# Values for four quads at once, first norm in place with statistics on VectorE, one context buffer, and a new order of all engines

## The diff under test

- The values (probabilities times V) are made for four quads of heads at once: `values(g, b)` is called twice per group with 16 matmuls, where `values(g, pair)` was called four times with 8. The probabilities have five buffers instead of three.
- The first norm takes its statistics from `bn_stats` and `bn_aggr` on VectorE instead of two ScalarE passes per sequence, and writes its result in place, into `x_in`; the tile `xn` is gone.
- The context has one buffer instead of two, so its load waits for the transposes of the group before.
- The depth is 9, and the order of stages is another one on every queue and in the ring of PSUM banks.

```diff
-DEPTH = 8
+DEPTH = 9
-PR_BUFS = 3
+PR_BUFS = 5
-        c_in = sb("c_in", [P, 2, BATCHES, D])
-        sum1 = sb("sum1", [P, BATCHES])
-        squares1 = sb("squares1", [P, BATCHES])
+        c_in = sb("c_in", [P, BATCHES, D])
+        stats = sb("stats", [P, BATCHES, 6])
+        mv = sb("mv", [P, BATCHES, 2])
-        xn = sb("xn", [P, BATCHES, D])
...
-        XNT, GU3, GU4, CT, GU5, QP, DN, HT0, HT1, OT0, KP, OT1, XQT, VP, HT2, AT, GU0, GU1, OP, GU2 = range(20)
+        GU4, CT, DN, GU5, QP, HT0, OT0, KP, OT1, XQT, HT1, HT2, VP, AT, GU0, OP, GU1, GU2, XNT, GU3 = range(20)
...
             def load_x(g):
-                wait_from(sp, xn_ready, 2 * (g - 1))
+                wait_from(sp, xnT_ps, g - 1)
             def load_c(g):
-                wait_from(sp, cT_ps, g - 1)
-                sp.dma_start(c_in[:, g % 2], c_g[g]).then_inc(ctx_loaded[g % 2], 16)
+                wait_from(sp, cT_ps, g)
+                sp.dma_start(c_in[:], c_g[g]).then_inc(ctx_loaded, 16)
...
+            def scale_and_shift(g, aggregated, steps, mean_var, var, minus, rs, sh, applied):
+
+                pool.wait_ge(aggregated, 4 * g + 4)
+                nc.gpsimd.tensor_scalar(var[:], mean_var[:, :, 1], LN_EPS, None, ALU.add).then_inc(steps, 1)
+                nc.gpsimd.tensor_tensor(minus[:], mean_var[:, :, 0], minus_one[:], ALU.mult).then_inc(steps, 1)
+                wait_from(pool, applied, 2 * g)
+                pool.wait_ge(steps, 4 * g + 2)
+                nc.gpsimd.tensor_tensor(rs[:], var[:], minus_half[:], ALU.pow).then_inc(steps, 1)
+                pool.wait_ge(steps, 4 * g + 3)
+                nc.gpsimd.tensor_tensor(sh[:], minus[:], rs[:], ALU.mult).then_inc(steps, 1)
...
+            def statistics(src, st, steps, g):
+                wait_from(dve, steps, 4 * g)
+                for b in range(BATCHES):
+                    dve.bn_stats(st[:, b], src[:, b]).then_inc(steps, 1)
+
+            def aggregate(st, mean_var, steps, scaled, g):
+                dve.wait_ge(steps, 4 * g + 2)
+                wait_from(dve, scaled, 4 * g)
+                for b in range(BATCHES):
+                    dve.bn_aggr(mean_var[:, b], st[:, b]).then_inc(steps, 1)
...
-            def values(g, pair):
-                b = pair // 2
-                pe.wait_ge(p_ready, 8 * g + 2 * pair + 2)
-                if pair == 0:
+            def values(g, b):
+                pe.wait_ge(p_ready, 8 * g + 4 * b + 4)
+                if b == 0:
                     wait_from(pe, oT_ready, 2 * g)
                     pe.wait_ge(mT_ready, 2 * g + 2)
-                if pair == 2:
+                else:
                     pe.wait_ge(oT_ready, 2 * g + 1)
                     if g + 1 < GROUPS:
                         pe.wait_ge(mT_ready, 2 * g + 3)
-                for q in (2 * pair, 2 * pair + 1):
-                    q4 = q % 4
+                for q4 in range(4):
                     for i in range(4):
...
-                transposes(xn, XNT).then_inc(xnT_ps, 1)
+                transposes(x_in[:, g % 2], XNT).then_inc(xnT_ps, 1)
```

More of the change, by code:

```diff
@@ L147, in flamingo_block @@
         x_loaded = [sem(f"x_loaded{i}") for i in range(2)]
-        ctx_loaded = [sem(f"ctx_loaded{i}") for i in range(2)]
+        ctx_loaded = sem("ctx_loaded")
         ln1 = sem("ln1")
@@ L220, in group @@
             return g if 0 <= g < GROUPS else None
[L223 to L242, removed]
-        XNT, GU3, GU4, CT, GU5, QP, DN, HT0, HT1, OT0, KP, OT1, XQT, VP, HT2, AT, GU0, GU1, OP, GU2 = range(20)
+        RING = [(7, gu_act, 8, 6),
+                (2, cT_lo, 1, 1),
+                (9, o_ready, 1, 1),
+                (7, gu_read, 4, 4),
+                (2, qf_ready, 4, 4),
+                (8, hqT_lo, 4, 1),
+                (5, attn_ready, 2, 1),
+                (2, kf_ready, 4, 4),
+                (5, attn_ready, 2, 2),
+                (6, xqT_lo, 1, 1),
+                (8, hqT_lo, 4, 2),
+                (8, hqT_lo, 4, 4),
+                (2, v_ready, 1, 1),
+                (5, aT_lo, 1, 1),
+                (6, gu_read, 4, 1),
+                (5, x1_ready, 1, 1),
+                (6, gu_act, 8, 2),
+                (6, gu_read, 4, 2),
+                (1, xnT_lo, 1, 1),
+                (6, gu_read, 4, 3)]
+        GU4, CT, DN, GU5, QP, HT0, OT0, KP, OT1, XQT, HT1, HT2, VP, AT, GU0, OP, GU1, GU2, XNT, GU3 = range(20)
         GU_USE = [GU0, GU1, GU2, GU3, GU4, GU5]
@@ L274, in weight_tiles @@
             tiles = []
-            for i, (w, src) in enumerate(((wqT, x_in[:, 0]), (wkT, x_in[:, 1]), (wvT, c_in[:, 0]), (woT, c_in[:, 1]))):
+            for i, (w, src) in enumerate(((wqT, x_in[:, 0]), (wkT, x_in[:, 1]), (wvT, c_in[:]), (woT, wo_in))):
                 b = ring[:, i, :].rearrange("p (k t) -> p k t", k=KD)
@@ L312, in _ @@
                 sp.dma_start(x_in[:, i], rows(w)).then_inc(w_loaded, 16)
-            for i, w in enumerate((w_v, w_o)):
-                sp.dma_start(c_in[:, i], rows(w)).then_inc(w_loaded, 16)
+            sp.dma_start(c_in[:], rows(w_v)).then_inc(w_loaded, 16)
+            sp.dma_start(wo_in, rows(w_o)).then_inc(w_loaded, 16)
             gu = gu_in.rearrange("p (t d) -> p t d", d=D)
@@ L384, in _ @@
             for it in range(ITERS):
-                if (g := group(it, 0)) is not None:
-                    load_x(g)
+                if (g := group(it, 2)) is not None:
+                    send_q(g, 0)
                 if (g := group(it, 2)) is not None:
@@ L397, in _ @@
                 if (g := group(it, 2)) is not None:
+                    send_k(g, 1)
+                if (g := group(it, 2)) is not None:
                     send_k(g, 2)
+                if (g := group(it, 0)) is not None:
+                    load_c(g)
+                if (g := group(it, 8)) is not None:
+                    store(g)
                 if (g := group(it, 2)) is not None:
                     load_ops(g)
[L401 to L404, removed]
                 if (g := group(it, 4)) is not None:
@@ L482, in _ @@
             for it in range(ITERS):
+                if (g := group(it, 1)) is not None:
+                    scale_and_shift(g, ln1, ln1_scale, mv, var_e, neg, rstd, shift, xn_ready)
+                if (g := group(it, 2)) is not None:
+                    split_1(qf, qparts, q_split, g, qf_ready)
+                if (g := group(it, 2)) is not None:
+                    split_1(kf, kparts, k_split, g, kf_ready)
+                if (g := group(it, 7)) is not None:
+                    block_scale(qh, hq_steps, g)
+                if (g := group(it, 4)) is not None:
+                    split_max(g, 1)
+                if (g := group(it, 5)) is not None:
+                    add_bias(g)
+                if (g := group(it, 2)) is not None:
+                    split_2(qf, qparts, q_split, g)
+                if (g := group(it, 2)) is not None:
+                    split_2(kf, kparts, k_split, g)
+                if (g := group(it, 5)) is not None:
+                    minus_mean(g, sum2, neg2, ln2, ln2_scale)
+                if (g := group(it, 5)) is not None:
+                    scale_of_squares(g, squares2, var_e2, neg2, rstd2, shift2, ln2, ln2_scale, xn2_ready)
+                if (g := group(it, 3)) is not None:
+                    split_max(g, 0)
+                if (g := group(it, 6)) is not None:
+                    product_A(g, 0)
+                if (g := group(it, 5)) is not None:
+                    block_scale(qx, xq_steps, g)
                 if (g := group(it, 6)) is not None:
                     product_C(g, 0)
[L485 to L488, removed]
                 if (g := group(it, 6)) is not None:
@@ L624, in _ @@
             for it in range(ITERS):
+                if (g := group(it, 6)) is not None:
+                    squares(g, x1[:, g % X1_BUFS], xn2, squares2, neg2, ln2, ln2_scale)
+                if (g := group(it, 7)) is not None:
+                    up_A(g, 0)
+                if (g := group(it, 5)) is not None:
+                    exponential(g, 4)
+                if (g := group(it, 2)) is not None:
+                    high(xnT[0][:], XNT, xnT_ps, g + 1, q_ps, g, xnT_hi)
+                if (g := group(it, 7)) is not None:
+                    gate_up_C(g, 0)
@@ new lines, in _ @@
+                if (g := group(it, 6)) is not None:
+                    normalise(xn2, x1[:, g % X1_BUFS], ln2_scale, rstd2, shift2, g, xqT_ps, xn2_ready)
+                if (g := group(it, 7)) is not None:
+                    gate_A(g, 1)
+                if (g := group(it, 5)) is not None:
+                    exponential(g, 5)
+                if (g := group(it, 5)) is not None:
+                    take_oT(g, 0)
+                if (g := group(it, 7)) is not None:
+                    up_A(g, 1)
@@ new lines, in _ @@
+                if (g := group(it, 2)) is not None:
+                    high(cT[0][:], CT, cT_ps, g + 1, v_ps, g, cT_hi)
+                if (g := group(it, 5)) is not None:
```

(245 more changed lines are left out.)

178 lines of the change are left out of this document (8 added, 170 removed).

## The computation

```python
def attention(query, key, value):                 # 16 heads of 16 channels
    Q, K, V = query @ W_q.T + b_q, key @ W_k.T + b_k, value @ W_v.T + b_v   # then split in heads
    scores = einsum('bhqd,bhkd->bhqk', Q, K) / sqrt(16)
    return einsum('bhqk,bhkd->bhqd', softmax(scores), V) @ W_o.T + b_o

def fp4_quant_dequant(x):                         # blocks of 16 along the last dim
    scale = maximum(max(abs(xb)) / 6, 1e-12)
    return grid_value(searchsorted(mid, abs(xb / scale))) * sign(xb) * scale

def ffn(x):                                       # 256 -> 704 -> 256
    h = silu(fp4_linear(x, w_gate)) * fp4_linear(x, w_up)
    return fp4_linear(h, w_down)                  # fp4_linear quantises x and w

x = x + tanh(g_xattn) * attention(layernorm(x), ctx, ctx)
x = x + tanh(g_ffn) * ffn(layernorm(x))
```

## The kernel as it stood

| | |
|---|---|
| time, median of 3 | 2022.59 us (2019.9 to 2023.55) |
| the profiled execution's own time | 2021.09 us |
| its span | 2019.3 us |
| TensorE matmul busy | 1888.7 us (94%) |
| TensorE weight load busy | 1632.6 us (81%) |
| VectorE busy | 1787.1 us (89%) |
| ScalarE busy | 1470.7 us (73%) |
| GpSimd busy | 1179.9 us (58%) |
| chain that ended last | TensorE 71%, VectorE 22%, the rest 7% |

### Its profile

One profiled execution on the slowest core, in us unless ns is written; L12 is line 12 of the kernel. 1 busy time (PEld: TensorE's weight loads), 2 busy tenths in 40 slices (PEclk: granted clock), 3 DMA queues, 4 the chain that ended last, 5 costly groups with the idle time before them and its releaser, 6 DMA issues.

```text
span 2019.3 us, 50508 instructions
## 1 busy us (share of the span) xinstructions
PE 1888.7 (94%) x18232; PEld 1632.6 (81%) x18232; DVE 1787.1 (89%) x2606; ACT 1470.7 (73%) x3861; POOL 1179.9 (58%) x1740
## 2 busy tenths in 40 slices
PE   1568999999999999999999999999999999999996
PEld 1457888888888888888888888888888888888876
DVE  6236999999999999999999999999999999999997
ACT  1567877777877777777778777777777787777652
POOL 2235665666566666656666666666566656666551
PEclk6788999999999999999999999999999999999998
DMA  2465555455545555554555455545555554555300
GB/s 87 102 126 117 116 121 121 119 116 118 126 112 121 119 123 115 119 125 116 117 119 126 109 124 119 126 112 118 125 118 115 119 126 112 123 117 115 80 23 22
DMA packets 206471, 226.33 MB, mean 112 GB/s; under 512 B 27280, under 2 KB 193680, under 8 KB 193936
## 3 DMA queue, kind: packets, MB, share of 16 engines
q1 hardware_dynamic: 199696, 221.53, 48.2%
q10 hardware_dynamic: 6528, 1.57, 0.4%
HBM read 154.34 MB, written 67.11 MB: 110 GB/s over the span
## 4 chain that ended last, share of the span: by engine, by line
PE 71%; DVE 22%; DMA 2%; ACT 2%; issue 2%; SPq 1%; POOL 0%; ACTq 0%; DVEq 0%; POOLq 0%
PE ring L892 49%; PE ring L914 6%; PE s_bank L989 4%; PE st_bank L959 4%; DVE hqT L736 4%; PE pv_bank L977 4%; DVE qx_c L726 3%; DVE x L806 2%; DVE xn L732 2%; DVE xn L719 2%; PE ring L1009 2%; PE ring L932 1%; DVE qx_v L722 1%; DMA qs<-mT 1%; DVE qx_v L728 1%
## 5 line engine op out<-in xcount | busy, mean ns | idle before, releaser
L892 PE MATMUL ring<-wguT,xqT 128*128 128x512 f32 (+1 forms) x2304 | 581.2, 388 | 0.7 <-DVE xqT L736 0.7
L892 PEld LDWEIGHTS ring<-wguT,xqT 128*128 128x128 f32 x2304 | 401.3, 190 | 48.3 <-DVE xqT L736 1.9
L616 ACT ACTIVATE pr<-st_bank 128x512 f32<-128x512 f32 x512 | 307.1, 600 | 149.0 <-PE st_bank L959 147.2
L783 DVE TENSOR_REDUCE mneg<-s_bank 128x8 f32<-128x1024 f32 x256 | 310.1, 1211 | 53.0 <-PE s_bank L989 53.0
L429 POOL TENSOR_SCALAR neg<-sum 128x2 f32<-128x2 f32 x128 | 114.8, 897 | 255.1 <-ACT xn L564 250.5
L892 PE MATMUL ring<-wdT,hqT 128*128 128x256 f32 x1920 | 252.2, 284 | 0.0
L892 PEld LDWEIGHTS ring<-wdT,hqT 128*128 128x128 f32 x1920 | 240.2, 190 | 0.0
L959 PE MATMUL st_bank<-qs,ks 99*128 99x128 bf16 x2048 | 204.1, 222 | 17.5 <-DMA qs<-mT 12.2
L467 POOL TENSOR_TENSOR h<-u,yh 128x512 f32<-128x512 f32 x128 | 170.8, 1335 | 46.0 <-issue 41.9
L959 PEld LDWEIGHTS st_bank<-qs,ks 99*128 99x128 bf16 x2048 | 124.9, 99 | 78.0 <-issue 52.9
L989 PE MATMUL s_bank<-ks,qs 96*128 96x128 bf16 x2048 | 159.4, 221 | 10.3 <-DMA ks<-k_scr 8.5
(11 more groups left out here) (135 smaller groups left out, 4759.3 us busy)
## 6 DMA issues: line engine op xcount, KB each, us to landing
ks<-k_scr SPq DMA_DIRECT2D x384, 128.0 KB, 6.8
q_scr<-qparts SPq DMA_DIRECT2D x384, 64.0 KB
k_scr<-kparts SPq DMA_DIRECT2D x384, 64.0 KB
qs<-q_scr SPq DMA_DIRECT2D x64, 384.0 KB, 4.7
x_in<-in_x_dram SPq DMA_DIRECT2D x64, 256.0 KB, 3.0
c_in<-in_ctx_dram SPq DMA_DIRECT2D x64, 256.0 KB, 2.9
qs<-q_scr SPq DMA_DIRECT2D x64, 256.0 KB, 5.3
x<-in_x_dram SPq DMA_DIRECT2D x64, 256.0 KB, 2.7
```

The lines of the kernel that those rows point to most:

```text
L616: nc.scalar.activation(pr[:, n % PR_BUFS], st_bank[:].rearrange("p (h t) -> p h t", h=4), ACT.Exp).then_inc(p_ready, 1)
L783: dve.tensor_reduce(mneg[:, b, 8 * (i % 2):8 * (i % 2) + 8], s_bank[:].rearrange("p j (h t) -> p (j h) t", t=SEQ), AX.X, ALU.max, negate=T ...
L892: ins = pe.matmul(dst, lhs[a][k], rhs[b][k], start=(first and k == 0 and i == 0), stop=(k == n - 1 and i == 2))
```

## Timing with the edit

The edit cost 7.0% of the run time.

| | before | after |
|---|---|---|
| time, median | 2023.07 us (2019.9 to 2023.56, 4 runs) | 2165.03 us (2161.87 to 2171.28, 4 runs) |
| ratio of the times | | 1.0703, 95% interval 1.0676 to 1.0731 |
| TensorE / VectorE busy | 94% / 89% | 89% / 85% |
| ScalarE / GpSimd busy | 73% / 58% | 63% / 51% |
| chain that ended last | TensorE 71%, VectorE 22% | VectorE 42%, DMA 24%, sync queue 13%, TensorE 4% |

What follows compares the result with a forecast made beforehand. It took TensorE as the limit, VectorE close behind. TensorE's idle time (18 us) and the joints (6 us) made 24 us to be won; half was expected: 2022.6 - 12 = 2011 us, range 1975 to 2043.

Steps and rivals of the forecast that it cites:

- the new depth and the rotated loop: Stage order at depth 9, mostly a rotation of the loop moving first transposes and down product; charged nothing.
- The strongest way to the other side: VectorE at 97% of the period paces, ring banks come free late: 20 us more, 2042 us; slower overall had chance 0.33.
- The gain at TensorE: In the steady loop, TensorE's idle time, 18 us, and 6 us at joints could be won; half expected.
- no matmul would be added: On TensorE, the change was said to leave every matmul in place.
- the joints: Where halves of the values follow each other directly on TensorE: 0.05 us per removed joint, two per iteration, 6 us.
- The estimate of 0.68 us and 0.3 us: First-norm statistics added to VectorE per iteration: 0.68 us like the 512-element reduction, about 0.3 us for two small aggregations.
- the 12 us: Whole-kernel gain expected: half of the 24 us to be won, as VectorE has less slack left.
- The stretched operations: VectorE's 512-element bf16 tensor_scalar, 1.14 us, read as stretched by GpSimd beside it; another order might shrink it.

## Looking back

### Why the prediction was wrong

**Outcome.** I forecast 2011 us, 12 us faster; measured were 2165 us, 142 us slower and far outside the range of 1975 to 2043 us. The main cause is the place of the nine loads of the score operands (1.5 MB) on the sync queue. The new order put them behind the store, which waits for VectorE's result, and ahead of the residual load. With those loads alone moved ahead of the context load and the store, and all else of the change kept, the kernel took 2021.2 us, 1.0000 (0.9989 to 1.0011) of the time before.

**How the place of the loads costs time.** VectorE's result of a group, its store, 4.2 us of issuing the nine loads, 8.7 us until the residual of a later group has landed in the buffer that the store empties, 1.3 us of bias on GpSimd, the residual addition and 15.4 us of VectorE's work up to the next result close a ring of 31.6 us, against an iteration of 29.2 us before. With the residual load and the bias left out the kernel took 2059.4 us, so 106 of the 142 us go with the part of the ring behind the operand loads (and with the 1.3 us of bias and the 256 KB per iteration that this run spared). The remaining 36 us go with a second path from the same place, result, operand loads (9.3 us to land in the turn read), row scores; that is read from the chain of that run, which takes this path in about half of the iterations, and isn't isolated.

**The step that failed.** I took what bounds the kernel from the engines' busy time and said of the new depth and the rotated loop "I charge it nothing". That term is the one that failed: the new order made an iteration 2.4 us longer, and this was gone when the nine loads moved. An order is also a list of what stands behind what on the sync queue, and I didn't price that queue at all. The strongest way to the other side that I named, VectorE as the pacer by its work at 97% of the period, was not what happened either: VectorE was busy for 269.7 of 300 us, less than the 280.7 before. With the loads moved it was busy for 291.0 of 300 us, the 97% that I had forecast, and the time was that of the kernel before.

**The gain at TensorE.** That no matmul would be added was right. At the joints, where one half of the values now follows the other directly, I had put 6 us. They gave more: the busy time of the values' matmuls went from 166.3 us to 138.4 us over the whole run (139.3 us with the loads moved). Such a group's busy time overlaps that of its neighbours, so TensorE's own total fell by less, from 1888.7 to 1879.9 us with the loads moved. It didn't become time. With the loads moved TensorE was idle for 5.1 of 300 us, where it had been idle for 2.9 us. What the shorter joints gave, the waits between the engines took back.

**The statistics on VectorE.** The estimate of 0.68 us and 0.3 us per iteration was near: two operations of 0.41 us and two of 0.16 us. In the kernel as measured the larger two lie on the ring's VectorE part (0.74 us of its 31.6); no run shortens them there. With the loads moved, shortening them by 0.5 us per iteration took the time from 2021.2 to 2008.3 us: less than half of VectorE's saved work, 32 us in all, shows. That is one of the places to which the 12 us went that I had hoped for; where the rest went stays open.

**The stretched operations.** Some did shrink, as I thought they might, and others took their place. The 512-element bf16 tensor_scalar went from 1.14 to 0.29 us, and the scaling of `h` from 2.6 to 1.6 us, but the scaling of `xn` went from 0.68 to 1.76 us and a 1408-element bf16 subtraction from 0.88 to 1.90 us. These last two lie on the ring and lengthen it by 2.1 us together, nearly its whole excess over 29.2 us. They alone are no cause of the loss: with the loads moved the scaling of `xn` still took 1.76 us and the subtraction 1.38 us on average, and the loss was gone. In the turn read, a 1.3 us product on GpSimd had started just ahead of each, at 1026.65 us for the scaling at 1026.73 us and at 1020.53 us for the subtraction at 1020.68 us. The Trainium skill, in "SBUF — State Buffer", section "Who interferes with whom", says that VectorE and GpSimd share a pair of ports as a lock and that issue order decides who is blocked. The rows fit that, as GpSimd came first both times, but no run here isolates it.

**What my first explanation missed.** I first took the wait for the residual for all of it. With the operand loads ahead of the store but behind the context load, the wait for the residual went away and the kernel took 2272.0 us. With the residual load put between the store and the operand loads it took 2289.5 us. A late load isn't mended by moving it ahead of any one neighbour: the first move put 1.5 MB right ahead of ScalarE's 12 KB transfer of the maxima rows, the second put the landing of the store ahead of the operands.

### What to carry to other kernels

When a diff reorders a software pipeline, write down the order of the DMA queue too, and for each wait on it (here the store's for the result) list what stands behind and needn't wait for it. Follow each buffer that is stored and filled again as a ring, through engines and queue, and compare its length with the iteration: here a ring of 31.6 us set the time, though no engine was busy for more than 29.4 us of it. Here the bulk loads belonged where nothing small and urgent followed them at once, and a fix is judged by the new chain, not by the wait that went away.

### What the runs showed of the hardware

- A small transfer from another queue wasn't quick beside bulk ones. ScalarE's 12 KB transfer took 5.9 and 7.8 us in two neighbouring iterations of the kernel with the operand loads between context load and store, when the sync queue had just issued 1.5 MB, and TensorE waited 1.64 and 3.54 us for it. With the same loads issued 8 us ahead of the transfer TensorE didn't wait for it from 600 to 1200 us; how long the transfer then took, no row shows. The Trainium skill, in "DMA: Bandwidth & Descriptors", section "Issuing engines are not separate DMA queues", says that transfers issued by different engines run on the same 16 DMA engines and interleave. The trace agrees that another queue gives no way around the bulk.
- A wait of TensorE cost more than its length. In the same kernel, TensorE had been busy for 0.59 us of the 4 us up to 1045.5 us, and then ran at a granted clock of 0.59 and 0.50, close to its lower level of 1.2 GHz, until it was back at 0.98. The 12 matmuls of the keys took 2.71 us there and 1.67 us in the iteration before, where the wait had been 1.64 us. Columns: the stretch, its length, busy us of TensorE, its weight loads, VectorE, ScalarE and GpSimd, then the granted clock, DMA share and GB/s.

```profile
1041.50:1045.50 4.00, 0.59 (x24) 0.32 (x12) 3.86 (x8) 1.50 (x4) 2.72 (x6) 1.00 0.84 147
1045.60:1048.30 2.70, 2.67 (x16) 2.67 (x17) 0.30 (x1) 0.60 (x1) 0.53 (x1) 0.59 0.02 4
1048.30:1049.40 1.10, 1.10 (x8) 1.04 (x7) 0.00 (x0) 0.82 (x3) 0.00 (x0) 0.50 0.79 246
1049.40:1052.00 2.60, 2.60 (x30) 2.59 (x29) 2.41 (x4) 2.32 (x7) 1.68 (x2) 0.98 0.39 104
```
